# Two graph layers: the last four panels of the adjacency stay in the ring for the second layer

**Profiler page.** The page is one execution under the profiler, slowest core; times in us unless marked ns, Lnnn a source line. Parts: engine busy times, 40 slices in busy tenths (PEclk is TensorE's granted clock), DMA queues, the critical chain, the costliest instruction groups (busy, mean ns, idle before and its releaser), DMA issues. The chain is left out here.

```text
span 680.0 us, 16169 instructions
## 1 busy us (share of the span) xinstructions
PE 604.5 (89%) x7390; PEld 381.0 (56%) x7390; DVE 510.7 (75%) x310; ACT 111.5 (16%) x389; POOL 56.2 (8%) x79
## 2 busy tenths in 40 slices
PE   5879999999999999999999899988787757878675
PEld 4646666666666666666655596644554534445342
DVE  8996666666666696666679789599998878778783
ACT  5212222222222222211114040000000000000000
POOL 2910000000000000000000022001101101010020
PEclk9999999999999999999998988989999999878898
DMA  9999999999999999999999999999999999999990
GB/s 241 349 349 349 342 342 343 338 341 343 337 325 321 297 294 294 288 293 292 299 227 236 297 264 227 369 365 374 358 360 362 360 357 359 357 359 353 362 310 8
DMA packets 178809, 214.90 MB, mean 316 GB/s; under 512 B 12572, under 2 KB 137252, under 8 KB 178740
## 3 DMA queue, kind: packets, MB, share of 16 engines
q1 hardware_dynamic: 142912, 160.76, 76.0%
q10 hardware_dynamic: 34260, 51.79, 23.8%
q0 software_dynamic: 1568, 1.31, 0.6%
HBM read 211.21 MB, written 1.31 MB: 313 GB/s over the span
## 5 line engine op out<-in xcount | busy, mean ns | idle before, releaser
L807 DVE STREAM_TRANSPOSE big<-big 128x2048 f32<-128x2048 f32 x100 | 223.8, 2284 | 97.2 <-PE TT L435 97.2
L836 DVE STREAM_TRANSPOSE big<-big 128x4096 f32<-128x4096 f32 (+1 forms) x51 | 220.1, 4344 | 32.4 <-DMA big<-in_adj_dram 32.3
L593 PE MATMUL H<-big,e_sb 128*64 128x256 f32 (+1 forms) x1440 | 196.1, 429 | 49.0 <-DVE big L836 46.4
L593 PEld LDWEIGHTS H<-big,e_sb 128*64 128x64 f32 x1440 | 110.2, 146 | 130.6 <-DVE big L836 48.4
L435 PE MATMUL TT<-big,e_sb 128*64 128x256 f32 x1600 | 178.6, 382 | 4.6 <-DMA big<-in_adj_dram 3.5
L458 PE MATMUL H<-big,t_sb 32*64 32x512 f32 x2560 | 177.9, 590 | 0.0
L435 PEld LDWEIGHTS TT<-big,e_sb 128*64 128x64 f32 x1600 | 114.7, 138 | 60.7 <-DMA big<-in_adj_dram 5.2
L667 ACT COPY t_sb<-TR 32x126 f32<-32x126 f32 x320 | 81.7, 255 | 271.9 <-PE TR L447 267.6
L465 PE MATMUL H<-big,t_sb 32*64 32x256 f32 x1280 | 105.2, 375 | 3.2 <-issue 3.2
L458 PEld LDWEIGHTS H<-big,t_sb 32*64 32x64 f32 x2560 | 92.3, 131 | 18.6 <-DVE big L807 6.2
L465 PEld LDWEIGHTS H<-big,t_sb 32*64 32x64 f32 x1280 | 50.0, 131 | 56.7 <-issue 28.3
(11 more groups left out here) (130 smaller groups left out, 195.7 us busy)
## 6 DMA issues: line engine op xcount, KB each, us to landing
big<-in_adj_dram SPq DMA_DIRECT2D x100, 1024.0 KB, 12.2
big<-in_adj_dram SPq DMA_DIRECT2D x100, 512.0 KB, 17.5
big<-in_adj_dram ACTq DMA_DIRECT2D x92, 512.0 KB, 17.5
big<-in_adj_dram SPq DMA_DIRECT2D x8, 256.0 KB, 15.2
big<-in_adj_dram ACTq DMA_DIRECT2D x8, 256.0 KB, 15.2
big<-in_x_dram SPq DMA_DIRECT2D x5, 256.0 KB, 5.8
res<-cen ACTq DMA_DIRECT2D x16, 64.0 KB, 5.8
out_dram<-obuf POOLq DMA_DIRECT2D x32, 32.0 KB, 5.4
```

The costliest lines, as they stand in the source:

```text
L593: mm = pe.matmul(H[R % 2][a:a + HALF, rows_in], f_sb[:, column_tile(v, c), :], piece(n)[:, :, c * BLK:(c + 1) * BLK], start=(j == 0 and c ...
L807: dve.transpose(blocks, blocks).then_inc(flipped, 1)
L836: dve.transpose(blocks, blocks).then_inc(unit_t_full, 1)
```

**Timings so far.**

| stretch, us | TensorE busy | VectorE busy | granted TensorE clock | DMA, GB/s |
|---|---|---|---|---|
| 120 to 300 (first layer) | 180.00 | 121.56 | 1.00 | 320 |
| 300 to 320 (first layer) | 20.00 | 11.54 | 1.00 | 292 |
| 340 to 360 (last panels, first pieces) | 18.45 | 15.54 | 0.98 | 212 |
| 408 to 416 (end of the chain between the layers) | 7.72 | 7.59 | 0.64 | 189 |
| 450 to 500 (second layer) | 42.57 | 47.62 | 1.00 | 366 |
| 600 to 650 (second layer) | 37.01 | 39.01 | 0.86 | 359 |

**Reference program.**

```python
h = relu(layernorm(x))
u = par_u[0] * par_u[1] * (diag_u[:, None] * h[:2048] @ W_u) + h[:2048]
i = par_i[0] * par_i[1] * (diag_i[:, None] * h[2048:] @ W_i) + h[2048:]
e = concat([u, i])
g = adj @ (adj.T @ e)
x = x + layernorm(g) * gamma + beta + h
f = relu(layernorm(x))
neigh = (adj @ f) / (adj.sum(axis=1, keepdims=True) + 1)
out = x + concat([f, neigh], axis=-1) @ W.T
```

**Patch.** The second layer takes its first four twentieths of the columns from the last four panels, which stand turned in the ring: TensorE multiplies them with f in `kept_panel`, before any piece. For that, the rows of f that belong to these columns (tiles 32 to 39) are made first and copied to the 32 partitions they are needed on (`factor_on`). The other 4096 columns come in 40 pieces of one form (2 MB, 32 partitions x 4 strips, rows of 512 columns) through ten places. A piece's load waits until the kept panel in its place has been used (`wait_place`, in half panels); no piece is loaded or turned in the first layer. TensorE takes pieces two at a time for groups 0 to 7. Sums that stood in the ring (`hT`, `nT`) move into other tiles. In the first layer, the first half of panel 0's products is issued after the third chunk of panel 1's shares, and a small product with gamma moves from panel 1 to panel 2. The view of a panel's turned columns is split in two (`x`).

```diff
+    KEPT = 4
     GW = 512
     GROUPS = N // GW
-    HALVES = 5
-    UNITS = GROUPS * HALVES
+    PAIRS = 4
+    SETS = PAIRS + 2
+    UNITS = 4 * GROUPS
     SLOT = 2 * CHUNK
-    SLOTS = 9
+    SLOTS = RING // 2
...
         def flipped_main(i):
             at = i * CHUNKS % RING * CHUNK
-            return big[:, at:at + 4 * CHUNK].rearrange("p (a t c) -> p a t c", a=2, t=HT)
+            return big[:, at:at + 4 * CHUNK].rearrange("p (x a t c) -> p a x t c", x=2, a=2, t=CT)
...
+        def kept_steps(n):
+            slot = 2 * n + 1
+            return 2 * (slot // CHUNKS) + (1 if slot % CHUNKS < 2 else 2)
+
+        def wait_place(engine, n):
+            if n < SLOTS:
+                step = kept_steps(n)
+                engine.wait_ge(kept_first, 2 * G * ((step + 1) // 2))
+                if step >= 2:
+                    engine.wait_ge(kept_second, 4 * (step // 2))
+                    engine.wait_ge(rest_odd, 2 * CB * (PANELS + step // 2))
+            else:
+                engine.wait_ge(unit_used, n - SLOTS + 1)
...
                 for R in range(CHUNKS):
                     if i == 0:
                         pe.wait_ge(e_ready, R + 1)
                     share(i, R)
+                    if i == 1 and R == 2:
+                        pe.wait_ge(unfoldT_ready, 1)
+                        add_panel(0, range(0, CB // 2, 2))
...
                 if i:
-                    add_panel(i - 1)
+                    add_panel(i - 1, range(CB // 2 if i == 1 else 0, CB, 2))
...
+            def kept_panel(i):
+                main, rest = flipped_main(PANELS - KEPT + i), flipped_rest(PANELS - KEPT + i)
...
+                pe.wait_ge(kept_dve, 2 * i + 2)
+                pe.wait_ge(kept_act, 2 * i + 2)
+                for b in range(CB):
+                    for a in range(2):
+                        for r in range(G):
+                            mm = to_main(0, b, r, a)
+                            if b == CB - 1:
+                                mm.then_inc(kept_first, 1)
+                for b in range(0, CB, 2):
+                    pairs = ((PANELS + i) * CB + b) // 2
+                    for a in range(2):
+                        for r in range(G):
+                            to_main(1, b, r, a)
...
+            pe.wait_ge(f_ready, 1)
+            for i in range(KEPT):
+                kept_panel(i)
+
+            for u in range(SETS):
+                wide = 2 if u < PAIRS else 1
+                for j in range(4):
+                    n = 8 * u + 2 * j if u < PAIRS else 4 * (u + 4) + j
...
+                    pe.wait_ge(unit_t_full, n + wide)
+                    for c in range(16):
...
+                        for w in range(wide):
+                            a = w if wide == 2 else c % 2
+                            mm = pe.matmul(H[u][HALF * a:HALF * a + HALF, 256 * h:256 * h + 256],
+                                           f_sb[:, column_tile(v, c), :], piece(n + w)[:, :, c * BLK:(c + 1) * BLK],
+                                           start=False, stop=(j == 3 and c >= 14), skip_group_check=True)
+                    mm.then_inc(unit_used, wide)
...
-                if i == PANELS - 2:
-                    turn_piece(0)
...
-            for n in range(1, FIRST):
-                turn_piece(n)
...
+            dve.scalar_tensor_tensor(f_sb[:, MAIN:TILES, :], c1[:, MAIN:TILES, :], 0.0,
+                                     both(rs_f[:, MAIN:TILES], REST), ALU.max, ALU.mult).then_inc(f_ready, 1)
+            dve.wait_ge(f_ready, 1)
+            dve.wait_ge(t_psum, PANELS)
+            for i in range(2):
+                for q in range(2):
+                    dve.tensor_copy(factor_on(i, q), factor_of(i)).then_inc(kept_dve, 1)
```

More of the change, by code:

```diff
@@ L142, in gnn_kernel, with hT @@
         res_n = cen
-        x1 = cen
+        c1 = res
+        x1 = res
+        cen_banks = cen[:, :, :].rearrange("p t e -> p (t e)").rearrange("p (b n) -> p b n", b=5)
+        nT = cen_banks[:, 0:2, :]
+        f_kept = t_sb
+        def hT(b):
+            return cen_banks[:, b, :] if b < 5 else obuf[:, :, :, :].rearrange("p u q e -> p (u q e)")
         H = [bank(f"H{b}") for b in range(6)]
@@ L212, in gnn_kernel @@
         x1_ready = sem("x1_ready")
+        kept_dve = sem("kept_dve")
+        kept_act = sem("kept_act")
+        kept_first = sem("kept_first")
+        kept_second = sem("kept_second")
         unit_t_full = sem("unit_t_full")
@@ L229, in gnn_kernel @@
         SPLIT = MAIN * P
-        out_main = out[0:SPLIT].rearrange("(a j s r k) e -> a r j k s e", a=2, j=4, s=4, r=G)
+        out_main = out[0:SPLIT].rearrange("(x a y s r k) e -> a r x y k s e", x=2, a=2, y=2, s=4, r=G)
         out_rest = out[SPLIT:N].rearrange("(j s r k) e -> r j k s e", j=4, s=2, r=G)
@@ L251, in column_tile @@
             return 8 * r + 4 * v + s if v < 2 else MAIN + 2 * r + s
[L253 to L265, removed]
@@ L267, in loaded, with place_of @@
-        def loaded(n):
[L269 to L277, removed]
+        ORDER = [4 * a + r for r in range(PAIRS) for a in range(2)] + [8, 9]
+        def place_of(n):
+            if n < 8 * PAIRS:
+                return ORDER[n // 8 * 2 + n % 2], n % 8 // 4, n // 2 % 2
+            return n // 4, n % 4 // 2, n % 2
@@ new lines, in strip @@
+        def strip(g, n):
+            R, v, h = place_of(n)
+            c = 2048 * (g // 2) + 1024 * v + 512 * (g % 2)
+            first = 2048 * h + 1024 * (R // 4) if R < 8 else SPLIT
+            r = R % 4 if R < 8 else 2 * (R - 8) + h
+            rows_of = adj[first:first + 1024].rearrange("(m r k) c -> r k m c", m=8, r=G)[r]
+            return piece(n)[BLK * g:BLK * g + BLK, :, :], rows_of[:, :, c:c + 512]
+        def loaded(n):
+            return 4 * 16 * (n // SLOTS + 1)
+        def kept_steps(n):
+            slot = 2 * n + 1
+            return 2 * (slot // CHUNKS) + (1 if slot % CHUNKS < 2 else 2)
@@ L303, in gnn_kernel, with factor_of, factor_on @@
         means = per_tile[:, 0:2 * TILES].rearrange("p (c t) -> p c t", c=2)
+        def factor_of(i):
+            return f_sb[BLK * i:BLK * i + BLK, MAIN:TILES, :].rearrange("p (r s) e -> p r s e", r=G)
+        def factor_on(i, q):
+            return f_kept[BLK * q:BLK * q + BLK, i % 2, :, :].rearrange("p (s r) e -> p r s e", r=G)
         def last_rows(n):
@@ L326, in _ @@
             for n in range(UNITS):
[L327 to L334, removed]
+                wait_place(sp, n)
+                for g in range(2):
+                    dst, src = strip(g, n)
+                    sp.dma_start(dst, src).then_inc(unit_full[n % SLOTS], 16)
             sp.wait_ge(obuf_ready, GROUPS)
@@ L371, in _ @@
                 pool.wait_ge(cr_ready, b + 1)
-                pool.tensor_tensor(cen[:, tiles(b), :], cen[:, tiles(b), :], res[:, tiles(b), :], ALU.add)\
+                pool.tensor_tensor(c1[:, tiles(b), :], f_sb[:, tiles(b), :], res[:, tiles(b), :], ALU.add)\
                     .then_inc(c1_pool, 1)
@@ L377, in _ @@
             for b in range(BANKS):
-                pool.tensor_tensor(x1[:, tiles(b), :], cen[:, tiles(b), :], both(x1_mean[:, tiles(b)], CT), ALU.add)\
+                pool.tensor_tensor(x1[:, tiles(b), :], c1[:, tiles(b), :], both(x1_mean[:, tiles(b)], CT), ALU.add)\
                     .then_inc(x1_ready, 1)
-            for R in range(GROUPS):
-                pool.wait_ge(obuf_ready, R + 1)
+            for o, R in enumerate(ORDER):
+                pool.wait_ge(obuf_ready, o + 1)
                 if R < 8:
                     for j in range(4):
-                        pool.dma_start(out_main[R // 4, R % 4, j], obuf[BLK * j:BLK * j + BLK, R % 2, :, :])\
-                            .then_inc(stored[R % 2], 16)
+                        pool.dma_start(out_main[R // 4, R % 4, j // 2, j % 2], obuf[BLK * j:BLK * j + BLK, o % 2, :, :])\
+                            .then_inc(stored[o % 2], 16)
                 elif R < GROUPS - 1:
@@ L467, in to_rest @@
                                      stop=(i == PANELS - 1 and b >= CB - 2), skip_group_check=True)
-                for b in range(0, CB, 2):
+                for b in blocks:
                     pairs = (i * CB + b) // 2
@@ L498, in _ @@
                     pe.wait_ge(tT_ready, i)
[L499 to L503, removed]
                 for R in range(CHUNKS):
@@ L507, in _ @@
                     share(i, R)
-                if i == 1:
-                    pe.wait_ge(late_ready, 1)
+                    if i == 1 and R == 2:
+                        pe.wait_ge(unfoldT_ready, 1)
+                        add_panel(0, range(0, CB // 2, 2))
+                if i == 2:
+                    pe.wait_ge(t_ready, G * 2)
+                    pe.wait_ge(gam_ready, 1)
+                    pe.matmul(TR[:, 0:P + 2], unfoldT[:, :], gam_center[:, :], start=True, stop=True)\
+                        .then_inc(late_t, 1)
                 if i == PANELS - 1:
@@ L556, in _, with to_main, to_rest @@
             mm.then_inc(mean_psum, 1)
```

(177 more changed lines are left out.)

89 lines of the change are left out of this document (32 added, 57 removed).

**Outcome.** Change in run time: +0.83%.

The kernel after took 687.07 us (685.04 to 688.22) beside 678.65 us of the kernel before on the same chip: 1.0083 times as long, 95% interval [1.0042, 1.0123]. It is slower by 0.8%. The profiled execution has a span of 686.2 us; 194.07 MB were moved instead of 214.90 MB.

A forecast was written before the change was run, and what follows sets the result against it. First layer bound by TensorE, second by loads: first piece near 407 us, plus 2, 40 pieces at 5.86 and 4 lost gives 647; a 17 us end gives 664 or 665. Predicted 665 us, between 655 and 677 (8 in 10).

The forecast's parts named there:

- the first layer: End of the first layer: 6 to 8 us back there, 1 or 2 at panel 0, ending near 382.
- the bytes alone bring little: Second reading: 21 MB less, about the 19 MB formerly loaded before f was ready, so bytes alone save nearly nothing.
- half panels free the places faster than 5.86 us each: Second layer, kept panels: places come free faster than a piece's 5.86 us, so loads set the pace.
- a slow start: Start of the second layer's loads: perhaps 4 us lost.
- the 647 predicted: End of the second layer's loads: 407 + 2 + 40 x 5.86 + 4 = 647 us.
- the sum: Second layer's loads: first piece starts near 407, plus 2, 40 pieces at 5.86 us and 4 lost.
- the end stays at 17 us: From the last piece to the span's end: 17 us, as in the kernel before.
- The strongest way to end slower: Kept panels at TensorE's lower clock, places at 7 us for ten pieces, no first-layer gain: 685 us.

**Why the prediction was wrong.**

**The main cause.** The kernel became slower (687.07 us beside 678.65) because two things in the second layer took back more than the change won. First, TensorE spent 64 us on the four kept panels, of which 16.0 us were gaps in which, by their timing, it waited for its instructions. Second, ScalarE's copies of finished sums stood behind its own load orders, so that the last piece lay about 10 us before it was turned. With the kept panels' products made 512 columns wide, for fewer instructions, and fewer loads ordered ahead of ScalarE's copies, the same change took 672.81 us, 0.9898 [0.9826, 0.997] of the kernel before; with the wider products alone it took 683.07 us, with the fewer orders alone 686.82. That the change itself could be a gain was right; the size of both terms was not in the prediction.

**Right: the first layer.** It was said to end near 382 us without pieces loading and being turned beside it. It ended at 382.05 (390.46 before), and f came 19.0 us later. The parts fit too: 1.6 us were won ahead of the last panels (1 or 2 expected) and 6.8 us in them (6 to 8 expected). One reason was not foreseen: 3.2 us of the 6.8 were two gaps of the kind that the kept panels then showed, in the last panels' products of the kernel before, beside its early loads.

**In keeping with the record: the bytes alone bring little.** The forecast set the bytes saved against those that the kernel before had loaded before f was ready. The kernel moved 20.8 MB less, and its loads ended only 3 us earlier (about 660 us instead of 663); but the slow kept panels are in this figure, and no run tried the bytes alone.

**Wrong: half panels free the places faster than 5.86 us each.** The forecast let the second layer run at the pace of its loads, 5.86 us a piece, and added only 4 us for a slow start, since a first-layer panel's products take 8.6 us and a panel makes room for two and a half pieces. But the split into halves raised the products from 192 to 320 a panel. With no load beside them the four panels took 42 us, without a gap (that kernel took 708.68 us in all, as its loads began so late); beside the loads they took 64 us, with a gap of 1.6 to 3.3 us every 6.0 to 7.0 us. With products twice as wide in three panels the gaps fell to 2.0 us. That TensorE waits there for its instructions is inferred, since no view names the wait, but closely: ten packets of 16 KB of instructions came in those 64 us, one beside each gap, and TensorE went on 2.6 to 2.9 us after that packet's start each time. Without loads the packets came every 4.1 us instead of about every 6.8. Why loads hold the packets back was not tried.

The loads ended near 660 us instead of the 647 predicted: 13 of the 22 us of error. Of these, 4.6 us came before the first piece was turned, at 419.48 where the sum gives 414.9. Some 2.8 of the 4.6 are the clock: the first half panel took 6.56 us (403.14 to the first load order at 409.70), nearly all of it at a granted clock of 0.50, the lower level of 1.2 GHz, to which it had fallen by the end of the chain between the layers (0.54 from 398 to 400 us); the same 128 products took 3.71 us later at 2.4 GHz. The rest is the first piece itself, 9.8 us from order to turn where the sum has 7.9.

**Wrong: the end stays at 17 us.** From the end of the loads to the end of the span it took 26 us, the other 9 us of the error. This term was copied from the kernel before, although the order on ScalarE had changed: before, it ordered fewer pieces ahead towards the end, and TensorE waited 0.8 us in all before the output's products; now it ordered four pieces between each pair of copies, at the pace at which the loads drain (8 orders in 23.42 us), and TensorE waited 22.6 us. The last sum that TensorE forms for two row groups together was copied some 15 us after it was complete. In the three runs with fewer load orders on ScalarE, or none, the last piece was turned within 3 or 4 us of the end of the loads; from that turn to the span's end it was 15.8 us in each of them, as in the kernel after.

**The strongest way to end slower** was named as places coming at 7 us instead of 5.86, by TensorE's lower clock, and no gain in the first layer: 685 us. That the time fits is luck, and the mechanism holds only in part. The first eight pieces did come 6.7 us apart (419.48 to 466.66), but mostly through the gaps, not the clock; the first layer did give its 8 us; and the late end was not seen at all.

**What to carry to other kernels.**

When an engine both orders loads and copies results, its load orders can be waits at the pace at which the loads drain (here 8 orders took 23.42 us): whatever stands behind them in its program comes that much later, so count the pieces ordered between a result and its copy. Splitting products to free a buffer earlier has a price in instructions, and beside the loads it can cost more than the earlier release brings (here 320 products a panel instead of 192, and 16.0 us of gaps). Two such faults can hide each other: mending one alone gave 0.3 or 4.0 us, neither clear of the noise, and mending both gave 14.3.

**What was not expected of the hardware.**

The same strips of 32 partitions ran at 362 GB/s ordered by two engines and at 217 GB/s ordered by one, in the same stretch of 500 to 600 us. The page "DMA: Bandwidth & Descriptors" of the Trainium skill says under "Rules for kernel authors" that spreading DMAs over the engines doesn't help bandwidth; for these strips the measurement says otherwise. With fewer loads ordered ahead on ScalarE, where its strips were the last ones left, the loads also fell to 214 and 204 GB/s (658 to 662 us). It is not the single queue by itself: in the first layer SyncE alone ordered the chunks of 128 partitions, and 320 GB/s were moved (120 to 300 us). Whether the narrow strips alone make the difference was not tried.

The same page ("Queues, rings and completion order") says that a DMA engine goes round its queues packet by packet, by which one queue of loads fewer should have helped the instructions. Here, with one queue, TensorE's gaps grew from 16.0 to 24.4 us and the packets of instructions came about every 9.2 us instead of 6.8; why was not tried.
